# A two-layer block: the attention's query, key and value weights are scaled where they are loaded

## The diff under test

The scaled copy beside the blocks goes, with its tensor in memory. The f32 weights of one unit are loaded straight from `wqkv` into a staging place (the two halves of `ohl`, and later a part of `xn` that is no longer used). The first four sets are scaled by ScalarE in the combining stage, the others by GpSimd in the attention, two operations of 128 x 512 elements after each of the unit's first two pairs of products for a unit's queries and keys, and after its last two for values. SyncE loads a set only when the one before has been scaled. The semaphores `w_qk` and `w_v` now count sets, and `ohl` lies elsewhere.

```diff
 def sp_blocks(K, e):
     for kg in range(G):
         e.dma_start(out=K.xn[:, kg, 0:2048].bitcast(F32), in_=K.wfT[kg * 128:(kg + 1) * 128, :]).then_inc(K.wf_in, 16)
-    for i in range(NB):
-        if i % 3 == 0 and i < 72:
-            m = i // 3
-            wait(e, K.a_wg, m - 7)
-            e.dma_start(out=K.xn[:, m % 8, 2048:4096].bitcast(F32),
-                        in_=K.wqkv[m // 3 * 128:(m // 3 + 1) * 128, m % 3 * 1024:m % 3 * 1024 + 1024]).then_inc(K.wg_in[m % 8], 16)
 
...
-        if i % 3 == 2 and i < 74:
-            m = i // 3
-            e.wait_ge(K.wg_in[m % 8], 16 * (m // 8 + 1))
-            wait(e, K.wg_st[m % 2], 16 * (m // 2))
-            e.activation(out=K.wg[:, m % 2, :], in_=K.xn[:, m % 8, 2048:4096].bitcast(F32), func=AF.Copy, bias=0.0, scale=K.gp[:, m // 3:m // 3 + 1]).then_inc(K.a_wg, 1)
-            e.wait_ge(K.a_wg, m + 1)
-            e.dma_start(out=K.wqkvb[m // 3 * 128:(m // 3 + 1) * 128, m % 3 * 1024:m % 3 * 1024 + 1024], in_=K.wg[:, m % 2, :]).then_inc(K.wg_st[m % 2], 16)
...
 
     for n in range(YR):
         load(n)
+    sp_weights(K, e, 0)
     for n in range(NT):
         if n + YR < NT:
             e.wait_ge(K.v_cb, n + 1)
             load(n + YR)
+        if n in (10, 18, 26):
+            sp_weights(K, e, (n - 2) // 8)
         if n >= 3:
             store(n - 3)
...
         turned(2 * j)
         turned(2 * j + 1)
+        if j % 4 == 3:
+            act_weights(K, e, j // 4)
...
-def sp_qk_weights(K, e, u):
-    c0 = 128 * (u % 8)
-    if u >= 2:
-        e.wait_ge(K.p_fill, NFILL["q", u - 2, 7] + 1)
-    for i in range(2):
-        e.dma_start(out=K.wqk_b[:, u % 2, :, i * 128:(i + 1) * 128],
-                    in_=K.wqkvb[:, i * 1024 + c0:i * 1024 + c0 + 128].rearrange("(kg p) m -> p kg m", p=128)).then_inc(K.w_qk[u % 2], 16)
-
-
-def sp_v_weights(K, e, g):
-    c0 = 2048 + 256 * (g % 4)
-    if g >= 2:
-        e.wait_ge(K.p_fill, NFILL["v", g - 2, 15] + 1)
-    e.dma_start(out=K.wv_b[:, g % 2, :, :], in_=K.wqkvb[:, c0:c0 + 256].rearrange("(kg p) m -> p kg m", p=128)).then_inc(K.w_v[g % 2], 16)
-
-
-def sp_first_weights(K, e):
-    for u in range(2):
-        sp_qk_weights(K, e, u)
-        sp_v_weights(K, e, u)
+
+
+WORDER = [("qk", 0), ("v", 0), ("qk", 1), ("v", 1)]
+for u_ in range(2, NU):
+    WORDER.append(("qk", u_))
+    if u_ % 2 == 0 and u_ // 2 + 1 < NU // 2:
+        WORDER.append(("v", u_ // 2 + 1))
+NWST = {f: i for i, f in enumerate(WORDER)}
+WST = [0]
+for f_ in WORDER:
+    WST.append(WST[-1] + (64 if f_[0] == "qk" else 32))
+
+
+def stage(K, i, half):
+
+    kind, n = WORDER[i]
+    if n < (10 if kind == "qk" else 6):
+        return K.ohl[:, 4 * half:4 * half + 4, :].bitcast(F32)
+    return K.xn[:, 6 + half, 0:2048].bitcast(F32).rearrange("p (b m) -> p b m", m=256)
+
+
+def sp_weights(K, e, i):
+
+    if i:
+        kind, n = WORDER[i - 1]
+        e.wait_ge(K.w_qk if kind == "qk" else K.w_v, n + 1)
+    kind, n = WORDER[i]
+    for half in range(2):
+        rows = slice(512 * half, 512 * half + 512)
+        if kind == "qk":
+            for x in range(2):
+                c0 = x * 1024 + 128 * (n % 8)
+                e.dma_start(out=stage(K, i, half)[:, :, x * 128:(x + 1) * 128], in_=K.wqkv[rows, c0:c0 + 128].rearrange("(kg p) m -> p kg m", p=128)).then_inc(K.wst_in, 16)
+        else:
+            c0 = 2048 + 256 * (n % 4)
+            e.dma_start(out=stage(K, i, half), in_=K.wqkv[rows, c0:c0 + 256].rearrange("(kg p) m -> p kg m", p=128)).then_inc(K.wst_in, 16)
+
+
+def act_weights(K, e, i):
+    kind, n = WORDER[i]
+    e.wait_ge(K.wst_in, WST[i + 1])
+    w = K.wqk_b if kind == "qk" else K.wv_b
+    for kg in range(G):
+        o = e.activation(out=w[:, n % 2, kg, :], in_=stage(K, i, kg // 4)[:, kg % 4, :], func=AF.Copy, bias=0.0, scale=K.gp[:, kg:kg + 1])
+    o.then_inc(K.w_qk if kind == "qk" else K.w_v, 1)
+
+
+def pool_weights(K, e, i, part):
+
+    kind, n = WORDER[i]
+    if part == 0:
+        e.wait_ge(K.wst_in, WST[i + 1])
+        e.wait_ge(K.p_fill, NFILL["q", n - 2, 7] + 1 if kind == "qk" else NFILL["v", n - 2, 15] + 1)
+    w = K.wqk_b if kind == "qk" else K.wv_b
+    e.drain()
+    for kg in (4 * part, 4 * part + 2):
+        o = e.tensor_tensor(out=w[:, n % 2, kg:kg + 2, :], in0=stage(K, i, part)[:, kg % 4:kg % 4 + 2, :], in1=K.gp[:, kg:kg + 2].unsqueeze(2).to_broadcast([128, 2, 256]), op=ALU.mult)
+    if part == 1:
+        o.then_inc(K.w_qk if kind == "qk" else K.w_v, 1)
+    e.drain()
...
             e.tensor_tensor(out=out, in0=K.raw[rows, m % 2, h, :], in1=K.rec[rows, m % 2, :], op=ALU.mult).then_inc(K.o_oh, 1)
+        if c < 2 and ("qk", u + 2) in NWST:
+            pool_weights(K, e, NWST["qk", u + 2], c)
+        if c >= 2 and u % 2 == 0 and ("v", u // 2 + 2) in NWST:
+            pool_weights(K, e, NWST["v", u // 2 + 2], c - 2)
     e.wait_ge(K.w_o, 16)
...
     for k in range(NR):
         u = k // 32
-        if k % 32 == 2 and u + 2 < NU:
-            sp_qk_weights(K, e, u + 2)
-            if u % 2 == 0 and u // 2 + 2 < NU // 2:
-                sp_v_weights(K, e, u // 2 + 2)
+        if k % 32 == 6 and ("qk", u + 2) in NWST:
+            sp_weights(K, e, NWST["qk", u + 2])
+        if k % 32 == 25 and u % 2 == 0 and ("v", u // 2 + 2) in NWST:
+            sp_weights(K, e, NWST["v", u // 2 + 2])
...
         if k >= 32 * 8 and k % 64 == 8:
             c = k // 64 - 4
+            if c == 0:
+                e.wait_ge(K.w_qk, 10)
             e.wait_ge(K.oh_st[c], 16 * 8)
...
-    sp_first_weights(K, e)
     sp_combine(K, e)
```

More of the change, by code:

```diff
@@ L82, in alloc @@
     D["x1f"] = d("x1f", [T, 1024], "Internal", F32)
-    D["wqkvb"] = d("wqkvb", [1024, 3072], "Internal", BF16)
     D["ohd"] = d("ohd", [8, 128, G, TC], "Internal", BF16)
@@ L179, in alloc @@
             r("yb", [128, 4, 1024], BF16)
-            r("wg", [128, 2, 1024], BF16)
             r("ttmp", [128, 1024], BF16)
@@ L214, in alloc @@
         p("oh", [128, 2, 512], BF16)
-        p("ohl", [128, G, 512], BF16)
         p("xr", [128, 4, 512], F32)
@@ L220, in alloc @@
         p("wv_b", [128, 2, G, 256], BF16)
+        p("ohl", [128, G, 512], BF16)
     D.update(sems(nc, st, "fence iot vset prm prmp wq_in wff_in wcast brx_in bs_in b_lo ws_ok"))
@@ L224, in alloc @@
     D.update(sems(nc, st, "p_q a_q p_st a_sr v_dg p_bc v_qw p_f p_h a_sg v_z p_tk v_tk"))
-    D.update(sems(nc, st, "p_y a_y p_tg v_tg wf_in v_ab p_ab v_te a_wg"))
+    D.update(sems(nc, st, "p_y a_y p_tg v_tg wf_in v_ab p_ab v_te"))
     D.update(sems(nc, st, "a_u v_cb v_st a_sq v_sp a_xr p_tx a_tx p_ff v_ff"))
-    D.update(sems(nc, st, "w_o o_one v_one ohl_in p_fill v_fill p_sim a_ex p_av v_raw v_rec o_oh v_sq v_prod a_lnc a_cb"))
+    D.update(sems(nc, st, "wst_in w_qk w_v w_o o_one v_one ohl_in p_fill v_fill p_sim a_ex p_av v_raw v_rec o_oh v_sq v_prod a_lnc a_cb"))
     for n, k in (("x_in", XR), ("xn_st", 4), ("x1_st", XR), ("ws_in", 2),
-                 ("xg_in", 6), ("wl", NS), ("y_st", 4), ("wg_in", 8), ("wg_st", 2),
+                 ("xg_in", 6), ("wl", NS), ("y_st", 4),
                  ("y_in", YR), ("res_in", YR), ("xf_st", 8),
-                 ("w_qk", 2), ("w_v", 2), ("kx_sw", 2), ("qx_sw", 2), ("sums_in", 2), ("oh_st", 4), ("xo_st", 4)):
+                 ("kx_sw", 2), ("qx_sw", 2), ("sums_in", 2), ("oh_st", 4), ("xo_st", 4)):
         D[n] = [st.enter_context(nc.semaphore(f"{n}{j}")) for j in range(k)]
@@ L789, in act_blocks @@
         e.wait_ge(K.y_st[j], 16 * NB // 4)
-    for j in range(2):
-        e.wait_ge(K.wg_st[j], 16 * 12)
 def dve_blocks(K, e):
@@ L1147, in fill @@
             m0 = 128 if f[0] == "k" else 0
-            e.wait_ge(K.w_qk[u % 2], 32 * (u // 2 + 1))
+            e.wait_ge(K.w_qk, u + 1)
             for kg in range(G):
@@ L1159, in fill @@
             _, g, j = f
-            e.wait_ge(K.w_v[g % 2], 16 * (g // 2 + 1))
+            e.wait_ge(K.w_v, g + 1)
             for kg in range(G):
```

## The computation

```python
xn = _layernorm(x)
xr = xn / norm(xn) * x.shape[-1] ** 0.5 * (gamma + 1.0)   # the norm's weight
qkv = xr @ w_qkv                                          # 1024 x 3072
q, k, v = heads(qkv)                                      # 16 heads of 64
x = x + softmax(q * 64 ** -0.5 @ k.T) @ v @ w_out + ternary_ffn(xn)
```

## The kernel as it stood

| | |
|---|---|
| time, median of 3 runs (lowest to highest) | 2823.75 us (2645.19 to 2868.53) |
| the profiled execution's own time | 2633.3 us |
| its span on the slowest core | 2631.4 us |
| PE, DVE, ACT, POOL busy | 2227.3, 1223.8, 1537.8, 528.8 us |
| DMA: bytes, mean rate | 352.40 MB, 134 GB/s |
| first and last block product (L765) | 729.0 and 1113.2 us |
| first and last ternary product (L901) | 1148.7 and 1322.4 us |

### Profiler output for the unedited kernel

The page is one execution under the profiler, slowest core; times in us unless marked ns, Lnnn a source line. Parts: engine busy times, 40 slices in busy tenths (PEclk is TensorE's granted clock), DMA queues, the critical chain, the costliest instruction groups (busy, mean ns, idle before and its releaser), DMA issues.

```text
span 2631.4 us, 45201 instructions; the slowest of 8 cores (2601.4 to 2631.4 us)
## 1 busy us (share of the span) xinstructions
PE 2227.3 (85%) x14062; PEld 1145.0 (44%) x14306; DVE 1223.8 (47%) x2349; ACT 1537.8 (58%) x1587; POOL 528.8 (20%) x494
## 2 busy tenths in 40 slices
PE   0227999998658889847799999999999999999999
PEld 0223444444224445423364444444445555555457
DVE  3335333334212321169955565655555555554634
ACT  1454333333112223256539999999988888888972
POOL 2431111111114444243201111111111111111110
PEclk9999999999879999979999999999999999999999
DMA  9666787878597787688623211212123232222235
GB/s 190 228 216 73 128 136 137 144 136 138 181 306 255 232 276 214 200 259 284 233 77 77 53 41 46 55 37 58 45 50 82 55 77 63 78 62 63 71 106 195
DMA packets 165199, 352.40 MB, mean 134 GB/s; under 512 B 60759, under 2 KB 77143, under 8 KB 161134
## 3 DMA queue, kind: packets, MB, share of 16 engines
q1 hardware_dynamic: 113774, 197.30, 24.3%
q0 software_dynamic: 36224, 124.93, 23.9%
q10 hardware_dynamic: 14976, 27.27, 2.7%
HBM read 396.56 MB, written 123.81 MB: 198 GB/s over the span
## 4 chain that ended last, share of the span: by engine, by line
PE 70%; DMA 12%; DVE 6%; issue 4%; ACT 4%; DVEq 3%; SPq 1%; POOL 1%; ACTq 0%; POOLq 0%
PE pbH L1201 15%; PE pbH L1189 10%; PE pbH L1150 9%; PE pbH L765 7%; DMA wsl<-wb,widx 7%; PE pbH L1174 5%; PE pbH L1162 4%; PE pbH L576 4%; PE pbH L616 4%; DMA xt<-x 4%; PE pbH L605 4%; PE pbH L620 2%; ACT sexp L1254 2%; DVE x1r L916 1%; PE pbH L1154 1%
## 5 line engine op out<-in xcount | busy, mean ns | idle before, releaser
L1254 ACT ACTIVATE sexp<-pbH,ebs 128x1024 bf16<-128x1024 f32 x1024 | 1071.8, 1114 | 166.8 <-PE pbH L1189 138.4
L1201 PE MATMUL pbH<-sexp,va 128*128 128x512 bf16 x1899 | 497.6, 379 | 9.4 <-DVE raw L1325 1.1
L765 PE MATMUL pbH<-wsl,xgT 128*128 128x512 bf16 x1242 | 304.9, 397 | 67.5 <-DMA wsl<-wb,widx 62.2
L1189 PE MATMUL pbH<-qx,kx 64*128 64x512 bf16 x2048 | 316.0, 381 | 15.9 <-ACT sexp L1254 14.5
L778 ACT CAST yb<-pbH 128x1024 bf16<-128x1024 f32 x80 | 81.0, 1012 | 337.1 <-PE pbH L765 326.6
L1150 PE MATMUL pbH<-xn,wqk_b 128*128 128x256 bf16 x2048 | 268.6, 275 | 2.6 <-SPq L238 2.2
L1201 PEld LDWEIGHTS pbH<-sexp,va 128*128 128x128 bf16 x2048 | 193.8, 98 | 143.9 <-issue 12.2
L1330 DVE RECIPROCAL rec<-rec 128x128 f32<-128x128 f32 x256 | 241.1, 943 | 7.0 <-DMA rec<-raw 7.0
L1150 PEld LDWEIGHTS pbH<-xn,wqk_b 128*128 128x128 bf16 x2048 | 180.9, 98 | 119.0 <-issue 100.0
L765 PEld LDWEIGHTS pbH<-wsl,xgT 128*128 128x128 bf16 x1280 | 126.0, 101 | 214.4 <-issue 93.0
L801 DVE COPY xgT<-pbH 128x1024 bf16<-128x1024 bf16 x80 | 55.3, 691 | 326.1 <-PE pbH L752 310.9
(11 more groups left out here) (192 smaller groups left out, 2669.0 us busy)
## 6 DMA issues: line engine op xcount, KB each, us to landing
xt<-x SPq DMA_DIRECT2D x64, 512.0 KB, 6.5
wb<-Wr POOLq DMA_DIRECT2D x16, 2048.0 KB, 23.2
yd<-yb ACTq DMA_DIRECT2D x80, 256.0 KB
x1d<-xt SPq DMA_DIRECT2D x32, 512.0 KB, 17.7
x1p<-x1d SPq DMA_DIRECT2D x32, 512.0 KB
x1f<-x1r SPq DMA_DIRECT2D x32, 512.0 KB, 4.5
xr<-x1f SPq DMA_DIRECT2D x64, 256.0 KB
rec<-raw SPq DMA_DIRECT2D x128, 128.0 KB, 2.2
```

The lines of the kernel that those rows point to most:

```text
L765: m = e.matmul(out=K.pb[2 * (i % 2) + half][:], lhsT=K.xgT[:, i % 4, kg, :], rhs=K.wsl[:, i % NS, kg * 1024 + half * 512:kg * 1024 + half ...
L1189: m = e.matmul(out=K.pb[2 * (t % 3) + half][:], lhsT=K.kx[rows, u % 2, lay, jb * 128:(jb + 1) * 128], rhs=K.qx[rows, u % 2, lay, c * TC:(c ...
L1201: m = e.matmul(out=K.pb[6][:], lhsT=K.va[:, (u // 2) % 2, jb, u % 2, 64 * h:64 * h + 128], rhs=K.sexp[:, t % 4, half * 512:half * 512 + 51 ...
L1254: e.activation(out=K.sexp[:, t % 4, :], in_=K.pbH[t % 3][:, 0:1024], func=AF.Exp, bias=K.ebs[:, u % 2, 4 * h + c:4 * h + c + 1]).then_inc( ...
```

## Forecast, written ahead of the run

The prediction took late expert weights to bound the block stage, then TensorE's own work, and VectorE to pace the combining stage. From 2633 us, -40 (blocks) +5 (combining) +3 (attention) gave about 2602 us, range 2565 to 2640 us.

## On the chip

New time over old: 0.9885, so faster.

The kernel became 1.2% faster: the ratio of the times is 0.9885, with a 95% interval of 0.9838 to 0.9932. The two executions of after that enter it took 2607.89 and 2608.13 us, the four of before 2629.45 to 2645.19 us; the medians of all six runs of each (2721.93 us after, 2644.09 us before) can't be set against each other, because in some executions one die ran at a lower granted clock, and the comparison leaves those out. The profiled execution of after took 2607.89 us (before 2633.3 us), its slowest core a span of 2606.3 us.

What follows compares the result with a forecast made beforehand.

Steps and rivals of the forecast that it cites:

- The main cause: Block stage: TensorE waited 62.2 us for expert weights; the scaled copy's 18.9 MB among 103.51 MB of DMA traffic would go.
- The gain in the blocks: Block stage: removing 76 us of transfer at 249 GB/s was forecast to gain 40 us together.
- The reason given: Block stage: TensorE's own work takes over as the limit later, so 25 us of the remaining waits count as gained.
- Where in the blocks: Block stage: start about 15 us earlier without the first eight loads' 4 MB, and 25 us from the remaining waits.
- The combining stage: Combining stage: ScalarE's 32 added operations, at most 28 us into 70 us idle; VectorE sets the pace; 5 us loss.
- the first weights no longer go ahead of the residual: Combining stage: transfers grow from 2 to 4 MB but no longer go ahead of the residual's; no separate size given.
- The attention: Attention: some 80 GpSimd operations add 101 us to an idle engine, some 13 MB more come in; 3 us loss.
- late row sums: Attention: late sums, named with VectorE's evictions as the source of the 3 us loss; no separate size.
- VectorE's evictions: Attention: named with late sums as the source of the 3 us loss; no separate size.
- The way to the other side: Attention: GpSimd's operations and SyncE's waits hold up VectorE's evictions, some 6 us per unit, 2700 us; slower by over 2% 0.07.

## Review

### Why the prediction was right

The prediction was 2602 us, the sum 2633 - 40 + 5 + 3 (from the blocks, the combining stage and the attention), and the profiled execution took 2607.89 us: a small gain inside 2%, as forecast. The main cause is the one it named. DMA traffic delayed the expert weights that TensorE waits for in the block stage, and the change took 18.9 of 103.51 MB out of that stage. With the whole copy put back beside the blocks and all else left as changed, the stretch from the first to the last block product went from 346.4 to 384.6 us (380.8 us before the change), and TensorE's wait for expert weights from 32.2 to 59.2 us in the mean of the cores (57.4 us before).

That the sum came within 6 us is in part luck. The blocks gave 5.6 us less than forecast; the stretches from the blocks to the attention gained 3.8 us where a loss of 5 us was forecast, and the attention lost 8.5 us more than forecast. The last two errors cancel almost wholly.

**The gain in the blocks.** Forecast were 40 us out of 76 us of transfer, because TensorE's own work becomes the limit once the waits are gone; how much of the 76 us that leaves was judged, not worked out from rows. Measured were 34.4 us between the two traces, and 38.2 us in the run with the copy put back. The reason given holds in part: in four of ten windows of 30 us from 760 us on TensorE had no idle time at all (before in none), but 32.2 us of waits for expert weights stayed. And the gain has a part that the prediction did not name. The waits fell by 25.2 us; some 10 us more came from TensorE's own work, which took 322.2 instead of 331.8 us for the same products, at a mean granted clock of 0.97 instead of 0.94. With the copy put back it took 333.0 us, at 0.93.

**Where in the blocks.** Forecast were 15 us from the first eight loads, by an earlier start, and 25 us from the rest. The first block product came no earlier (722.3 us before, 722.0 us after). With the first eight loads alone put back the stage lost 9.1 us, with all 24 loads 25.3 us: the start is no more costly than the bytes that go there. With the stores and ScalarE's scalings alone put back it lost 3.1 us, and with the whole copy back the scalings waited for no load, so ScalarE, freed of 24 operations, is no part of the gain that these runs could find.

**The combining stage.** Forecast was a loss of 5 us; it gained 4 us in all. The first to last ternary product took 2.3 us longer, with 32 added operations of ScalarE at 0.50 us each. But the way from the last block product to the first ternary product became 6.5 us shorter (37.1 to 30.6 us). The prediction had seen that the first weights no longer go ahead of the residual, and had set no price on it. With the whole copy put back in the blocks this stretch still took 31.2 us, so it isn't the copy's end. The traces show in its place that SyncE before loaded four sets of weights ahead of the residual there (4500 packets under 512 bytes in this stretch, after it 368); that this is the cause is argued, no run put those loads back alone.

**The attention.** Here a term was mis-sized: forecast was a loss of 3 us, measured were 11.5 us (1245.5 to 1257.0 us from the first to the last score product). The prediction counted GpSimd's 101 us as work on an idle engine, and 13 MB more of loads; the added operations took 82 us (GpSimd's busy time rose from 528.8 to 610.5 us), and the loads were 10.4 MB more in this stage (88.62 to 98.99 MB), since four of the sets come before it. Of the two ways that it named for the loss, late row sums and VectorE's evictions, the first was right. In the second the engine was right and the instruction was not: the evictions kept their length (691 and 692 ns for the copy of the values' sums), and the squares and a product of four columns were held while an added operation ran, in the trace 0.76 instead of 0.29 us and 0.89 to 1.00 instead of 0.23 us. The other way is SyncE: it waits for GpSimd before it sends the next set, and then the row sums go out behind 1 MB of weights. With that load sent three rounds later, behind the sums, VectorE's waits for the sums fell from 16.8 to 7.9 us and the stage from 1257.0 to 1252.9 us. This difference is small against the spread of the stage between executions of the changed kernel (1255.5 to 1261.1 us), and the waits are the firmer evidence. With GpSimd's operations narrowed to a thirty-second of their columns as well, the stage fell from 1252.9 to 1247.4 us, and the wait of TensorE for the squares from 7.8 to 1.5 us.

**The way to the other side.** The prediction's strongest way to a slower kernel was GpSimd's long operations and SyncE's waits for them, at 6 us for each of 16 units of the attention. Both happened, at 11.5 / 16 = 0.7 us a unit: in the trace TensorE waited 16 times for late squares, 0.6 us each on average (9.9 us).

### What to carry to other kernels

Traffic beside a stage that waits for loads is paid there even if no engine waits for that traffic itself. Here 18.9 MB cost 38.2 us, half of their 76 us at the stage's mean rate; the loads alone cost half of theirs too, the stores alone almost nothing, so put traffic back in parts to learn its price. A wait of TensorE can cost more than its length: with 25 us less of waits, its work was done some 10 us faster at a higher granted clock. Work put on an idle GpSimd is not free beside a busy VectorE: look at which of VectorE's instructions get longer. And where one queue carries both small urgent transfers and large early ones, let the urgent one go out first: three rounds of delay for the large one brought TensorE no wait for weights here.

### What was not expected of the hardware

GpSimd's operation on 128 x 512 elements with a broadcast factor took 1.04 us, less than the 1.26 us of its product of 64 x 512 elements with two full f32 operands. ScalarE's scaling of 128 x 256 elements took 0.50 us. A four-column product on VectorE grew from a mean of 229 to 591 ns beside GpSimd's added operations and came back to 235 ns when these were narrowed from 1.04 to 0.21 us: how long it is held goes by GpSimd's instruction, not by its own size. And beside the blocks the copy's loads put back alone cost 25.3 us, its stores (with their scalings) alone 3.1 us, and all together 38.2 us.
